# A transformer layer with 16 experts: expert tiles of 128 slots with stationary rows and 512 weight columns

### What is the reference?

```python
x = layernorm(x + attention(x))            # 16 heads of 64, softmax, output weights Wo
shared = silu(x @ Sg) * (x @ Su) @ Sd      # Sg, Su: 1024 x 1024
probs = softmax(x @ Wr)                    # 16 experts
topk_p, topk_i = top_k(probs, 2)
cw[t, e] = topk_p where e is one of the two, else 0
for e in range(16):                        # Wg, Wu: 1024 x 512, Wd: 512 x 1024
    routed += (silu(x @ Wg[e]) * (x @ Wu[e]) @ Wd[e]) * cw[:, e]
out = layernorm(x + routed + shared)
```

### What does the change do?

A tile has 128 slots, and there are 79. The turned rows are the stationary side of the gate and up products, and 512 weight columns stream, so the gated rows come out by rows; four transposes and a VectorE copy turn them (`rt_hturn`, `h_out`, new buffer `ht`). A run has 27 tiles. ScalarE copies the turned rows alone; the down product's two halves are copied by ScalarE and VectorE. Transposed rows and gated rows use the two halves of `psMV`, and the down product always `psA`. The tables of the placement are resized.

```diff
-TS = 256
+TS = 128
 NRT = 2 * T // TS + NE - 1
-TILES = [16 * s + r for r in range(16) for s in range(3) if 16 * s + r < NRT]
+RUN = (NRT + 2) // 3
+TILES = [RUN * s + r for r in range(RUN) for s in range(3) if RUN * s + r < NRT]
+PREV = [max([j for j in range(i) if TILES[j] // RUN == TILES[i] // RUN], default=None) for i in range(NRT)]
...
+        def wg(i, kc):
+            b = (TILES[i] // RUN) * 12288 + kc * 512
+            return wring[:, b:b + 512]
...
             def rt_turn(i):
+                pe.wait_ge(*at("xsr%d" % (i % 4), i))
+                if i == 0:
+                    claim("psMV")
+                else:
+                    pe.wait_ge(*at("xa", i - 1))
+                pb = M.bitcast(BF16)
+                for c in range(NCH):
+                    x = (i % 4) * 1024 + c * 128
+                    tr = pe.transpose(pb[:, c * TS:(c + 1) * TS], xsr[:, x:x + 128], cid[:, :])
+                tr.then_inc(*sig("tt", i))
+
+            def rt_gate(i):
+                b = gu_bank(("r", i, 0))
+                pe.wait_ge(*at("wt%d" % (TILES[i] // RUN), i))
+                pe.wait_ge(*at("xa", i))
                 claim(b.name)
+                for kc in range(NCH):
+                    x = ((i % 2) * NCH + kc) * TS
+                    mm = pe.matmul(b[:, 0:QT], xrt[:, x:x + TS], wg(i, kc), start=(kc == 0), stop=(kc == NCH - 1))
+                mm.then_inc(*sig("gt", i))
...
+            def rt_hturn(i):
+                pe.wait_ge(*at("hm", ("r", i, 0)))
+                if i > 0:
+                    pe.wait_ge(*at("hv", i - 1))
+                pb = V.bitcast(BF16)
+                for fc in range(4):
+                    h = (i % 2) * 512 + fc * 128
+                    tr = pe.transpose(pb[:, fc * TS:(fc + 1) * TS], hr[:, h:h + 128], cid[:, :])
+                tr.then_inc(*sig("th", i))
...
+            def rt_dn(i):
+                pe.wait_ge(*at("hv", i))
+                pe.wait_ge(*at("wd%d" % (TILES[i] // RUN), i))
+                claim("psA")
+                for hf in range(2):
+                    for fc in range(4):
+                        h = (i % 2) * 512 + fc * TS
+                        mm = pe.matmul(psA[:, hf * QT:(hf + 1) * QT], ht[:, h:h + TS], wd(i, fc, hf),
+                                       start=(fc == 0), stop=(fc == 3))
...
             rt_turn(0)
             for i in range(NRT):
-                rt_gu(i)
+                rt_gate(i)
+                if i > 0:
+                    rt_hturn(i - 1)
+                rt_up(i)
                 if i + 1 < NRT:
                     rt_turn(i + 1)
                 if i > 0:
                     rt_dn(i - 1)
+            rt_hturn(NRT - 1)
             rt_dn(NRT - 1)
...
             diagonals()
-            x_out(0)
             for i in range(NRT):
+                if i > 0:
+                    h_out(i - 1)
                 h_mult(("r", i, 0))
-                h_mult(("r", i, 1))
-                if i + 1 < NRT:
-                    x_out(i + 1)
                 if i > 0:
                     y_out(i - 1)
...
             def load_gu(i):
-                if i >= 3:
-                    gp.wait_ge(*at("gu", ("r", i - 3, 1)))
+                if PREV[i] is not None:
+                    gp.wait_ge(*at("gu", ("r", PREV[i], 0)))
...
             for i in range(NRT):
                 if i > 0:
                     store_y(i - 1)
-                if i == NRT - 2:
+                if i == NRT - 1:
                     turn_tile(4)
                     turn_tile(5)
```

More of the change, by code:

```diff
@@ L35 @@
 NSTG = 24
-TILES = [16 * s + r for r in range(16) for s in range(3) if 16 * s + r < NRT]
+RUN = (NRT + 2) // 3
+TILES = [RUN * s + r for r in range(RUN) for s in range(3) if RUN * s + r < NRT]
+PREV = [max([j for j in range(i) if TILES[j] // RUN == TILES[i] // RUN], default=None) for i in range(NRT)]
+LAST = [max(i for i in range(NRT) if TILES[i] // RUN == s) for s in range(3)]
 VB = 16 * 65
@@ L134, in write_program @@
         sbt("gap_t", [128, 24576], BF16, st_)
+        s7 = ExitStack()
+        ow = sbt("ow", [128, 2 * NB * 2 * NRT], BF16, s7)
+        s7.close()
         rrt = sbt("rrt", [128, 4 * 1024], F32, st_)
@@ L156, in write_program @@
         xst = sbt("xst", [128, 2 * NCH * QT], BF16, sc)
-        xrt = sbt("xrt", [128, 3 * NCH * TS], BF16, sc)
-        ctab = sbt("ctab", [128, 336], F32, sc)
+        xrt = sbt("xrt", [128, 6144], BF16, sc)
+        ctab = sbt("ctab", [128, 384], F32, sc)
         widx = sbt("widx", [128, NRT + 1], U32, sc)
@@ L163, in write_program @@
         sl2 = sbt("sl2", [128, NB], U32, sc)
-        sbt("gap_d", [128, 512], BF16, sc)
+        sbt("gap_d", [128, 352], BF16, sc)
         rc3 = sbt("rc3", [128, 3 * 1024], F32, sc)
         sbt("gap_e", [128, 1024], BF16, sc)
-        idxf = sbt("idxf", [128, 4 * NRT], F32, sc)
-        tix = sbt("tix", [128, 2 * NRT], U32, sc)
-        sbt("gap_g", [128, 460], BF16, sc)
+        idxf = sbt("idxf", [128, 2 * NRT], F32, sc)
+        tix = sbt("tix", [128, NRT], U32, sc)
+        sbt("gap_g", [128, 544], BF16, sc)
         s6 = ExitStack()
-        gt = sbt("gt", [128, 2 * NB * 48], F32, s6)
+        gt = sbt("gt", [128, 2 * NB * (NRT + 1)], BF16, s6)
         s6.close()
@@ L187, in write_program @@
         sbt("gap_f", [128, 512], BF16, sc)
-        hr = sbt("hr", [128, 2 * 4 * TS], BF16, sc)
+        hr = sbt("hr", [128, 2 * 512], BF16, sc)
+        ht = sbt("ht", [128, 2 * 512], BF16, sc)
         ss = sbt("ss", [128, 2 * QT], BF16, sc)
         sc.close()
-        itab = x1tl[:, 0:608].bitcast(F32)
+        itab = x1tl[:, 0:416].bitcast(F32)
         onr = stg[:, 8 * 1024:16 * 1024]
-        onw = xrt[:, 0:2 * NB * 2 * NRT].rearrange("p (c a i) -> p c a i", c=2 * NB, a=2)
-        cmpk = tmp[0][:, 0:256]
+        onw2 = ow[:, :]
+        onw = onw2.rearrange("p (c a i) -> p c a i", c=2 * NB, a=2)
+        cmpk = tmp[0][:, :]
         cmpt = wring[:, 0:2 * NRT * NE].bitcast(F32)
@@ L241, in write_program, with wu @@
         AFTER_FC = {4: (4, 5, 6, 7), 5: (1, 3, 5, 7), 6: (1, 3, 5, 7), 7: (1, 3, 5, 7)}
[L243 to L249, removed]
+        def wg(i, kc):
+            b = (TILES[i] // RUN) * 12288 + kc * 512
+            return wring[:, b:b + 512]
+        def wu(i, kc):
+            b = (TILES[i] // RUN) * 12288 + 4096 + kc * 512
+            return wring[:, b:b + 512]
         def wd(i, fc, hf):
-            b = (TILES[i] // 16) * 12288 + 8192 + fc * 1024 + hf * 512
+            b = (TILES[i] // RUN) * 12288 + 8192 + fc * 1024 + hf * 512
             return wring[:, b:b + 512]
@@ L264, in write_program @@
                 GU["s", t, fc] = len(GU)
-        GU["t", 0, 0] = len(GU)
         for i in range(NRT):
-            for fp in range(2):
-                GU["r", i, fp] = len(GU)
-            if i + 1 < NRT:
[L270 to L273, removed]
+            GU["r", i, 0] = len(GU)
         for t in range(4, 8):
@@ L283, in write_program @@
                 DN["s", t, b] = len(DN)
-        for i in range(NRT):
-            for tb in range(2):
-                DN["r", i, tb] = len(DN)
         for c in range(32):
             DN["c", c] = len(DN)
-        SK = [k for k in GU if k[0] != "t"]
+        SK = list(GU)
         SS = {k: n for n, k in enumerate(SK)}
@@ L551, in invert @@
                 claim(b.name)
[L552 to L557, removed]
+                for blk in range(NB):
+                    mm = pe.matmul(b[:, 0:2 * NRT], onr[:, blk * TS:(blk + 1) * TS],
+                                   onw2[:, (k * NB + blk) * 2 * NRT:(k * NB + blk + 1) * 2 * NRT],
+                                   start=(blk == 0), stop=(blk == NB - 1))
                 mm.then_inc(*sig("iv", k))
@@ L601, in rt_turn @@
             def rt_turn(i):
-                b = gu_bank(("t", i, 0))
-                pe.wait_ge(*at("xsr%d" % (i % 3), (i, 1)))
-                claim(b.name)
[L605 to L635, removed]
@@ L637, in rt_dn @@
-            def rt_dn(i):
[L638 to L649, removed]
+                pe.wait_ge(*at("xsr%d" % (i % 4), i))
@@ new lines, in rt_up @@
+            def rt_up(i):
+                b = gu_bank(("r", i, 0))
+                for kc in range(NCH):
+                    x = ((i % 2) * NCH + kc) * TS
+                    mm = pe.matmul(b[:, QT:E2], xrt[:, x:x + TS], wu(i, kc), start=(kc == 0), stop=(kc == NCH - 1))
+                mm.then_inc(*sig("gu", ("r", i, 0)))
+                freed[b.name] = ("hm", ("r", i, 0))
+            def rt_hturn(i):
[7 more added lines that the diff above has]
+                tr.then_inc(*sig("th", i))
@@ new lines, in rt_dn @@
+            def rt_dn(i):
+                pe.wait_ge(*at("hv", i))
[6 more added lines that the diff above has]
+                                       start=(fc == 0), stop=(fc == 3))
+                mm.then_inc(*sig("dn", ("r", i)))
+                freed["psA"] = ("yv", i)
+                freed["psA", "a"] = ("ya", i)
@@ L715, in silu @@
                 g = GU[k]
```

(134 more changed lines are left out.)

54 lines of the change are left out of this document (24 added, 30 removed).

### What does the profiler show before the change?

One profiled execution on the slowest core, in us unless ns is written; L12 is line 12 of the kernel. 1 busy time (PEld: TensorE's weight loads), 2 busy tenths in 40 slices (PEclk: granted clock), 3 DMA queues, 4 the chain that ended last, 5 costly groups with the idle time before them and its releaser, 6 DMA issues.

```text
span 3399.6 us, 53246 instructions; the slowest of 8 cores (3389.9 to 3399.6 us)
## 1 busy us (share of the span) xinstructions
PE 3243.4 (95%) x17031; PEld 1342.5 (39%) x17280; DVE 1287.1 (38%) x1493; ACT 2339.1 (69%) x2399; POOL 596.9 (18%) x846
## 2 busy tenths in 40 slices
PE   7999999999999999999999999999798999999998
PEld 3442222332333333333323333332344777777443
DVE  2331333343444434343433434343564222222343
ACT  1118999999999999999999999999201222222222
POOL 3331101111110101111011100100001333333344
PEclk9999999999999999999999999999899999999999
DMA  6222132233334324234324311132334465656675
GB/s 91 38 38 38 32 62 50 60 77 71 63 69 75 60 62 91 57 63 81 63 58 77 78 43 27 44 72 60 125 112 149 153 205 183 188 152 202 206 240 186
DMA packets 113124, 322.96 MB, mean 95 GB/s; under 512 B 19744, under 2 KB 37408, under 8 KB 101600
## 3 DMA queue, kind: packets, MB, share of 16 engines
q0 software_dynamic: 61856, 193.55, 27.4%
q1 hardware_dynamic: 51008, 125.98, 10.7%
HBM read 439.29 MB, written 117.18 MB: 164 GB/s over the span
## 4 chain that ended last, share of the span: by engine, by line
PE 89%; issue 3%; ACT 3%; DVE 2%; DMA 1%; POOL 1%; another core or an unknown queue 0%; ACTq 0%; DVEq 0%; POOLq 0%
PE psS L368 20%; PE psA L381 19%; PE psA L383 12%; PE psS L627 5%; PE psS L632 5%; PE psS L569 3%; PE psMV L350 3%; PE psS L574 3%; ACT pt L709 3%; PE psMV L646 2%; PE psA L646 2%; PE psMV L393 2%; PE psS L323 2%; PE psS L338 1%; PE psS L609 1%
## 5 line engine op out<-in xcount | busy, mean ns | idle before, releaser
L709 ACT ACTIVATE pt<-psS,biasb 128x1024 bf16<-128x1024 f32 x2048 | 2074.1, 1164 | 51.9 <-PE psS L370 44.5
L368 PE MATMUL psS<-qs,kt 64*128 64x512 bf16 x2048 | 779.2, 381 | 57.7 <-ACT pt L709 1.6
L381 PE MATMUL psA<-pt,va 128*65 128x512 bf16 x2048 | 828.4, 405 | 2.8 <-DVE astg L823 2.4
L370 PE MATMUL psS<-qs,kt 64*128 64x512 bf16 x2048 | 792.6, 387 | 0.0
L383 PE MATMUL psA<-pt,va 128*65 128x512 bf16 x2048 | 776.8, 379 | 0.0
L368 PEld LDWEIGHTS psS<-qs,kt 64*128 64x128 bf16 x2048 | 189.4, 93 | 877.5 <-issue 870.5
L720 ACT ACTIVATE ss<-psS 128x512 bf16<-128x512 f32 x158 | 94.2, 597 | 588.5 <-PE psS L632 346.7
L829 DVE RECIPROCAL dn<-dn 64x512 f32<-64x512 f32 x128 | 427.6, 3341 | 5.1 <-DMA dn<-sums 5.1
L381 PEld LDWEIGHTS psA<-pt,va 128*65 128x65 bf16 x2048 | 220.9, 108 | 475.8 <-issue 475.8
L1249 POOL TENSOR_TENSOR sq<-qs 128x512 bf16<-128x512 bf16 x64 | 76.1, 1189 | 939.1 <-DVE qs L806 939.1
L383 PEld LDWEIGHTS psA<-pt,va 128*65 128x65 bf16 x2048 | 227.4, 111 | 0.0
(11 more groups left out here) (205 smaller groups left out, 2967.2 us busy)
## 6 DMA issues: line engine op xcount, KB each, us to landing
moegu<-moew POOLq DMA_DIRECT2D x32, 1024.0 KB, 9.8
ysd<-yst SPq DMA_DIRECT2D x94, 256.0 KB
dn<-sums SPq DMA_DIRECT2D x64, 256.0 KB, 3.5
moedn<-moew POOLq DMA_DIRECT2D x16, 1024.0 KB, 9.7
wq<-wqi POOLq DMA_DIRECT2D x63, 256.0 KB, 4.1
xt<-xti POOLq DMA_DIRECT2D x15, 1024.0 KB, 14.4
rr<-xrow SPq DMA_DIRECT2D x28, 512.0 KB, 4.0
out<-rcf SPq DMA_DIRECT2D x24, 512.0 KB, 4.3
```

What stands on the lines that cost most here:

```text
L368: pe.matmul(psS[m % 2][:, 0:QT], kt[0:64, k:k + 128], qs[0:64, q:q + QT], start=True, stop=True)
L370: pe.matmul(psS[m % 2][:, QT:E2], kt[64:128, k:k + 128], qs[64:128, q:q + QT], start=True, stop=True).then_inc(*sig("S", m))
L381: pe.matmul(psA[0:65, 0:QT], va[:, v:v + 65], pt[:, o:o + QT], start=(j == 0), stop=(j == NJ - 1))
L709: ac.activation(pt[:, o:o + E2], psS[m % 2][:, :], AF.Exp, bias=biasb[:, n % 4:n % 4 + 1], scale=0.125).then_inc(*sig("E", m))
```

### How long did it take before?

| what | value |
| --- | --- |
| time, median of 3 runs | 3401.36 us |
| the profiled execution: its time, and its span in the trace (core 4) | 3401.17 us, 3399.6 us |
| spans of the 8 cores | 3389.9 to 3399.6 us |
| busy share: TensorE, ScalarE, VectorE, GpSimd | 95%, 69%, 38%, 18% |
| 2850 to 3000 us (routed stage): TensorE busy, granted clock | 149.31 of 150 us, 1.00 |
| the same stretch: transfer engines' busy share, rate | 0.56, 160 GB/s |
| 3162 to 3170 us: transfer engines' busy share, rate | 1.00, 368 GB/s |

### What was predicted before the run?

TensorE was taken to bound the routed stage, with all its saved work on the path. The terms summed as 3401 - 70 - 8 - 3 + 4 + 3 + 6 = 3333 us, range 3314 to 3362.

### Did it help?

Run time went down by 0.99%.

The changed kernel takes 0.9901 of the time before, 95% interval 0.9874 to 0.9928 (its executions took 3352, 3367, 3375 and 3381 us, those of the kernel before 3399.98 to 3402.08; executions in which a die ran at a lower clock, or which took over 1.5% more than the kernel's fastest, are left out here and below unless named). That is 34 us less where 68 were forecast. By the rule of 2% it counts as no change. The traced execution is the fastest one, 3352.04 us, with a span of 3350.5 us on core 2.

The account below looks back on a forecast made before the run.

Parts of the forecast that it names:

- The tile sum: Routed stage, TensorE: a new tile takes 5.86 us, 79 take 463 us against 532.5 before, so 70 us less.
- The turned rows' copy by ScalarE: Routed tile: one ScalarE copy of 1.02 us, covered only by the down matmuls (1.73 us), just fits with the semaphores.
- Weights: Routed stage: same weight bytes in 87% of the time, gates some 12 us from load issue, adding 6 us on slowest core.
- Start of the stage: Start of routed stage: TensorE's wait for VectorE's half of the first copy, and half clock behind it, go: 8 us less.
- shorter inversion matmuls: The inversion matmuls halve, which saves another 3 us.
- longer VectorE passes: In the placement, VectorE passes get longer and add 3 us.
- End of the stage: End of routed stage: next shared tile's load is issued only after the second last down product, adding about 4 us.
- The way to a slower kernel: Some 16 expert changes each stall the gate 5 to 6 us as three rings' loads coincide: 85 us, 3405 us; slower 0.03.

### Why was the prediction wrong?

It forecast 3333 us, 68 us less; 34 were measured. The main cause of the measured gain is what was forecast: a routed tile takes 5.85 us of TensorE, and 79 of them 462 us, where 47 tiles of 11.33 us took 532.5, so 70 us of work are gone. Half of it comes back, mainly as waits for expert weights: their reloads were put at 6 us on the slowest core and cost 20 on that of the traced execution, and 12 to 14 by the two kernels that leave them out. Next come the shared tiles ahead of the routed stage, put at nothing in sum and 9 us longer. Some 15 us are in no trace of the changed kernel.

- **The tile sum: right.** 5.86 us computed, 5.85 traced, in every undisturbed tile. The turned rows' copy by ScalarE, 1.02 us, is covered by the down product in steady state, with nothing to spare, as forecast. Eight matmuls of 512 columns take 1.73 us, 216 ns each. The Trainium skill, "TensorE: Matmul & The Clock Gate", section "Wait — 56ns, not 53.3ns?", puts the pitch of back-to-back matmuls with 512 columns at 215.7 ns in full clock; the trace agrees.
- **Weights: the step that failed.** The prediction said "2 MB at the 368 GB/s seen take 5.7 us alone but queue behind other loads. I take 6 us on the slowest core", and named coinciding loads of three rings only as its unlikely way to a slower kernel. They are the rule: an expert has some 4.5 tiles of 128 slots, the runs begin at 0, 27 and 54, so the three rings tend to change expert in the same rounds, and about 9.4 MB queue up. The trace of the changed kernel shows 260 to 410 GB/s while such a burst lasts, 337 in the mean; at that rate 9.4 MB take 28 us, an estimate, and three tiles take 17.6. On the slowest core the waits for weights are 12.1 us, and with half clock behind them the routed stage has 20 us more than on the core that has no such wait (493.9 against 473.7 us). Leaving the reloads out took 12 us off the kernel (0.986 against 0.9894 of the time before), and 13 us off a variant with another order of TensorE; the intervals overlap in each pair. Starting the runs at 0, 26 and 52 brought the waits for gate and up weights from up to 11.4 us to 1.0 on all four cores read, and the slowest of these cores from a median of 3364.0 us (eight executions) to 3347.5 (six), although a new wait of 9 us came behind the last tile. Before, with twice the time for a ring, TensorE waited for no weights from 2700 us on. The Trainium skill, "DMA: Bandwidth & Descriptors", section "Bandwidth", gives each of two cores that share a memory domain about 358 GB/s; as an estimate by that page 9.4 MB take 26 us. The trace agrees roughly, with the mean of 337 GB/s, though single windows of 2 us reach 410.
- **Start of the stage: the routed side right, the shared tiles ahead of it not.** The gain from VectorE's half of the copy was put at 8 us. From the first turn to the first gate 12.8 us passed before and 2.0 now, 10.8 less. The forecast of the shared tiles ahead was 3 us for shorter inversion matmuls and as much against for longer VectorE passes, nothing in sum. They grew by 9.2 us on the slowest core. The VectorE pass over all pairs and tiles takes 5.48 instead of 3.35 us and holds up the shared products (3.5 us), the wait for the placement is 5.5 instead of 3.8 us, and the first turn now goes to the bank that the last shared output still holds: 4.3 us. The prediction had not looked at which bank the turn writes. VectorE waits there for a store of its last output to land (5.0 us). That this store is slow because of weights is a reading of the traces and was not tried: the first load of the first ring goes out at 2589.8 us where it went out at 2479.0, so that all three rings load together, and the transfers still run at 337 GB/s from 2620 to 2630 us, where they had 158.
- **End of the stage: mechanism right, too small.** Forecast were 4 us, as the next shared rows are loaded only behind the second last down product. The wait for them is 5.1 us, and the pitch of the two groups behind it is 3.37 and 2.61 us instead of 1.73: 7.6 us in all, and 1.4 us for the last tile's VectorE copy. Loading the rows one tile earlier only traded this wait for one of 5.2 us for the last tile's down weights on core 5, with 4 us gained behind it; that kernel took 3354 us in three executions, and 3379 and 3416 in two others.
- **The way to a slower kernel** was put at 3405 us with 85 us of stalls. With the 7 us that the forecast itself has for longer VectorE passes and the end of the stage it would be 3412; in the trace the waits for weights on the slowest core were 12.1.
- **What no row of before could show.** Executions of the changed kernel differ by 29 us, those before, but for one, by under 7. In the execution of 3378.6 us (the kernel with the rows loaded earlier) the signal of the gated rows' transposes reaches VectorE 1 to 2 us late on two cores, and the down product waits 32 times, 17.8 us in sum, on the slowest. Only about 1.4 us of slack lie between that signal and its use. With the transposes ahead of the gate these waits vanish and five executions lie within 11 us, but the median stays at 3363 us, since TensorE then waits 2.3 to 5.0 us for the first tile's gated rows and the weights cost the same. So late signals are shown as a cost in that one execution and not in every long one, and why they come late is open: they also came with no weights reloaded, so the burst isn't what it takes.

In the traced executions the account closes. Work is 70.3 us less; the routed stage has 15.7 us of waits and half clock more than the 16.0 us that it had before; the shared tiles take 9.2 us more, and the other stages 3.0 and 0.7 less. That gives 49.1 us less, from 3399.6 to 3350.5, so 19 us short of the forecast: about 14 by the weights (20 instead of 6) and 9 by the shared tiles, less the 4 of the other stages, which were not forecast and are luck. The start and the end of the routed stage together came out as forecast: on the core without waits for weights it is 74.8 us shorter, and 70 + 8 - 4 = 74 were forecast. The gain of 34 us measured over all executions is some 15 us less than that of the traced one. That part is in no trace of the changed kernel, and its cause stays open; that the slowest of four cores took 13 to 17 us less at the median when the runs were shifted speaks for the coinciding loads, and late signals, seen in other kernels' traces, are the other candidate.

### What carries over to other kernels?

When a tile gets shorter and the bytes per unit of work stay, check not only the mean rate but the burst: which loads can fall together, how long they then take, and how many (now shorter) tiles the prefetch spans; a different start of each stream can part them, though here it also put one new wait of 9 us behind the last tile. Passes that run over all pairs and tiles grow with the number of tiles, even where padding shrinks. And a chain between engines with a microsecond of slack is not covered: count the slack of each hand-over, and put the producer as far ahead of its use as the order allows.

### What did the runs show of the hardware?

- A TensorE group's semaphore step can come 1 to 2 us behind the group's end, at about the end of the group that follows it (one at 2831.80 us for transposes that ended at 2830.05, with the next group's end at 2831.77). It was seen on some cores of some executions, mostly on one group of a kernel: the gated rows' transposes where the up product follows them, the gate where the up product follows it. In both kernels without reloads one core had some of the up group's signals late as well, by up to 0.9 and 0.5 us.
- After waits of TensorE of 5.03 us and of 5.13 us the next group ran at half clock (8 matmuls in 3.37 us instead of 1.73); after a wait of 1.37 us at 2638.25 us it did not.
- Each gather of weights with all indices out of bounds still makes packets. With the reloads left out, core 2 moves 267.76 instead of 314.93 MB, 15 experts' weights less, and its packets under 512 bytes rise from 28,480 to 32,320: 3,840, or 128 for each of these 30 gathers.
